# Moving the output bias of a fused expert MLP from a TensorE product to a VectorE add on the residual rows

**Profile.** How to read it: one execution, slowest core, us unless ns; L and a number is a source line. 1 busy time by engine, 2 the same in 40 slices (tenths; PEclk the granted TensorE clock), 3 DMA queues, 4 the chain that set the end, 5 groups by cost and what they waited for, 6 DMA issues and landing times.

```text
span 130.2 us, 2448 instructions
## 1 busy us (share of the span) xinstructions
PE 121.8 (94%) x773; PEld 106.1 (81%) x773; DVE 97.1 (75%) x323; ACT 72.7 (56%) x158; POOL 68.4 (53%) x127
## 2 busy tenths in 40 slices
PE   5989997799999999999999999999999999999950
PEld 5958886699988899999888999988889679796830
DVE  3089899975999998668898966776594649888471
ACT  4079985555239979872999644339892050222230
POOL 6258646067886765788875658876460200121030
PEclk9999999999999999999999999999999999999997
DMA  1799999982000000000000000000000000134036
GB/s 54 212 279 315 189 122 286 351 247 102 5 5 0 0 0 0 5 0 3 0 0 0 5 0 0 0 0 5 0 3 0 0 0 0 48 118 161 0 115 207
DMA packets 9709, 9.24 MB, mean 71 GB/s; under 512 B 1674, under 2 KB 9442, under 8 KB 9698
## 3 DMA queue, kind: packets, MB, share of 16 engines
q1 hardware_dynamic: 9426, 9.06, 24.6%
q10 hardware_dynamic: 272, 0.03, 0.2%
HBM read 7.00 MB, written 2.10 MB: 70 GB/s over the span
## 4 chain that ended last, share of the span: by engine, by line
PE 70%; DVE 17%; POOL 7%; issue 3%; ACT 0%; POOLq 0%; DVEq 0%
PE dn L925 29%; PE up L888 16%; PE tp L888 6%; PE up L821 4%; DVE xr L660 4%; PE misc L888 3%; POOL gs_n L336 3%; DVE h_lo L590 2%; PE tp L844 2%; PE tp L829 2%; DVE proj L645 2%; PE dn L910 2%; POOL gs_ne L337 2%; POOL rstd L345 2%; POOL gs_f L340 1%
## 5 line engine op out<-in xcount | busy, mean ns | idle before, releaser
L336 POOL TENSOR_TENSOR gs_n<-gs_row,half_pos 64x1 f32<-64x1 f32 x32 | 25.0, 782 | 25.1 <-DVE gs_row L553 24.6
L925 PE MATMUL dn<-wo_lo,h_hi 128*128 128x256 f32 x128 | 33.4, 292 | 0.1
L925 PE MATMUL dn<-wo_hi,h_hi 128*128 128x256 f32 x128 | 32.6, 284 | 0.9 <-DVE wo_hi L701 0.9
L925 PE MATMUL dn<-wo_hi,h_lo 128*128 128x256 f32 x128 | 32.5, 288 | 0.6 <-DVE h_lo L590 0.6
L925 PEld LDWEIGHTS dn<-wo_hi,h_hi 128*128 128x128 f32 x128 | 22.7, 189 | 1.5 <-ACT h_hi L401 1.1
L925 PEld LDWEIGHTS dn<-wo_lo,h_hi 128*128 128x128 f32 x128 | 22.7, 190 | 1.3 <-issue 1.3
L925 PEld LDWEIGHTS dn<-wo_hi,h_lo 128*128 128x128 f32 x128 | 22.4, 190 | 1.4 <-DVE h_lo L590 0.8
L345 POOL TENSOR_TENSOR rstd<-ve,half_neg 128x1 f32<-128x1 f32 x16 | 9.3, 584 | 21.6 <-DVE ve L617 20.4
L340 POOL TENSOR_TENSOR gs_f<-gs_ne,neg_two 64x1 f32<-64x1 f32 x31 | 18.6, 600 | 2.6
L888 PE MATMUL up<-xT_hi,wi_hi 128*128 128x512 f32 x40 | 15.7, 392 | 0.3 <-ACT wi_hi L437 0.3
L888 PE MATMUL up<-xT_lo,wi_hi 128*128 128x512 f32 x40 | 15.8, 395 | 0.1
(11 more groups left out here) (159 smaller groups left out, 242.3 us busy)
## 6 DMA issues: line engine op xcount, KB each, us to landing
xr<-in_x SPq DMA_DIRECT2D x4, 512.0 KB, 8.0
wo_raw<-in_L_cond_Wo SPq DMA_DIRECT2D x2, 1024.0 KB, 6.0
out<-xr SPq DMA_DIRECT2D x8, 256.0 KB, 2.2
wi_raw<-in_L_cond_Wi SPq DMA_DIRECT2D x4, 256.0 KB, 3.3
wi_raw<-in_L_cond_Wi SPq DMA_DIRECT2D x1, 1024.0 KB, 6.9
gb<-in_L_cond_gamma SPq DMA_DIRECT2D x2, 128.0 KB, 4.9
gb<-in_L_cond_beta SPq DMA_DIRECT2D x2, 128.0 KB, 6.6
w_sb<-in_L_cond_gate_w SPq DMA_DIRECT2D x1, 64.0 KB, 6.4
```

What stands on the lines that cost most here:

```text
L336: finish(g.tensor_tensor(gs_n[:, i:i + 1], d, half_pos[0:2 * R, :], ALU.pow))
L925: last = nc.tensor.matmul(dn[d % 2][:, 0:H], h[:, k, cut], w[:, b, k, :], start=False, stop=(n == len(order) - 1))
```

**Old kernel.**

| what | before |
|---|---|
| time, median of 3 runs | 133.7 us (131.97 to 133.74) |
| profiled execution: its time, its span | 132.0 us, 130.2 us |
| busy share of the span: TensorE, VectorE, ScalarE, GpSimd | 94%, 75%, 56%, 53% |
| share of the chain that ended last: TensorE, VectorE, GpSimd | 70%, 17%, 7% |
| VectorE busy in the up phases of blocks 1, 2, 3 | 10.45 of 10.91, 9.99 of 10.91, 7.99 of 10.90 us |
| TensorE busy in the same phases | 10.91, 10.91, 10.90 us |

**Task.**

```python
def _L0_cond_ref(input_tensor, expert_idx, Wi, bi, Wo, bo, gamma, beta):
    ...
    h = jax.nn.gelu(jnp.einsum('bsh,bhi->bsi', input_tensor, Wi_b) + bi_b[:, None, :], approximate=False)
    o = jnp.einsum('bsi,bih->bsh', h, Wo_b) + bo_b[:, None, :]
    r = o + input_tensor
    mu = jnp.mean(r, axis=-1, keepdims=True)
    var = jnp.mean(jnp.square(r - mu), axis=-1, keepdims=True)
    y = (r - mu) * jax.lax.rsqrt(var + LN_EPS)
    return y * g_b[:, None, :] + be_b[:, None, :]
    ...
x = _L0_cond_ref(x, itok_B_0_7, ...)
x = _L1_cond_ref(x, condB_safetyscore, ...)
return x
```

**Change tried.** From block 1 on the matmul for bo is left out, and the first matmul of a down tile on `h_hi` opens the accumulator. Once per block, behind the fifth up unit's work, VectorE adds bo, loaded to all 128 partitions in advance, to the four tiles of token rows in place; the transposes of these rows were taken earlier. Block 0 keeps the matmul, and the split now covers one expert's bo in place of two.

```diff
-        bo2 = sb("bo2", [2, B, H])
-        bo_hi2 = sb("bo_hi2", [2, B, H], F32R)
-        bo_mov = sb("bo_mov", [P, B, H], F32R)
+        bo2 = sb("bo2", [2, H])
+        bo_hi2 = sb("bo_hi2", [2, H], F32R)
+        bo_mov = sb("bo_mov", [P, H], F32R)
...
+        bo_rows = sb("bo_rows", [P, B, H])
...
-            for b in range(B):
-                sp.dma_start(bo2[:, b, :], bo[bass.ds(e[b], 1), :].to_broadcast([2, H])).then_inc(bo_in, 16)
+            sp.dma_start(bo2[:], bo[bass.ds(e[0], 1), :].to_broadcast([2, H])).then_inc(bo_in, 16)
...
             rows_of(1)
+            for b in range(B):
+                sp.dma_start(bo_rows[:, b, :],
+                             bo[bass.ds(e[b], 1), :].to_broadcast([P, H])).then_inc(bo_rows_in[b], 16)
...
             def bo_split():
 
-                dve.wait_ge(bo_in, 16 * B)
+                dve.wait_ge(bo_in, 16)
                 dve.wait_ge(consts, 4)
                 v.tensor_copy(bo_sta[0:2, :], bo_sgn[:].to_broadcast([2, P]))
                 link(v.tensor_copy(bo_hi2[:], bo2[:]))
-                v.scalar_tensor_tensor(out=bo_mov[0:2, :, :], in0=bo2[:], scalar=ident[0:2, 1:2],
+                v.scalar_tensor_tensor(out=bo_mov[0:2, :], in0=bo2[:], scalar=ident[0:2, 1:2],
                                        in1=bo_hi2[:].bitcast(F32), op0=ALU.mult, op1=ALU.subtract,
                                        reverse1=True).then_inc(bo_done, 1)
+
+            def rows_plus_bo(blk):
+
+                b = blk // BPS
+                if blk <= BPS:
+                    dve.wait_ge(bo_rows_in[b], 16)
+                dve.wait_ge(tx_done, KH * (blk + 1))
+                rows = xr[:, blk * TB:(blk + 1) * TB, :]
+                v.tensor_tensor(rows, rows, bo_rows[:, b, :].unsqueeze(1).to_broadcast([P, TB, H]), ALU.add)
...
+                    if blk >= 1 and it == 4:
+                        rows_plus_bo(blk)
...
-                nc.tensor.matmul(dn[d % 2][:, 0:H], bo_sta[:], bo_mov[:, b, :], start=True, stop=False)
+                if blk == 0:
+                    nc.tensor.matmul(dn[d % 2][:, 0:H], bo_sta[:], bo_mov[:], start=True, stop=False)
...
                     last = nc.tensor.matmul(dn[d % 2][:, 0:H], h[:, k, cut], w[:, b, k, :],
-                                            start=False, stop=(n == len(order) - 1))
+                                            start=(blk > 0 and n == 0), stop=(n == len(order) - 1))
```

More of the change, by code:

```diff
@@ L184, in cond_seq_kernel @@
         bo_done = sem("bo_done")
+        bo_rows_in = [sem(f"bo_rows_in{i}") for i in range(B)]
         bn_done = sem("bn_done")
```

**Forecast.** TensorE was taken to hold the chain from about 24 to 103 us, VectorE in block 0 and from 107 us. The sum 1.2 + 0.5 - 0.3 = 1.4 us less gave 132.3 us, range 130.7 to 133.6 us.

**After the run.** Slower: a run takes 1.5% more time than it did.

| | before | after |
|---|---|---|
| time, median of 22 runs each | 133.17 us | 135.0 us |
| ratio to before | | 1.0153, 95% interval 1.0105 to 1.0202 |
| profiled execution: its time, its span | 132.0, 130.2 us | 135.97, 133.9 us |
| TensorE, VectorE busy | 121.8, 97.1 us | 123.9, 99.7 us |
| share of the chain: TensorE, VectorE, GpSimd | 70%, 17%, 7% | 30%, 26%, 30% |

One run of 411.0 us after the change stands apart from all others and is not explained; the median does not feel it. Each ratio compares the fast runs of a kernel with the fast runs of the kernel before that were taken beside them, while the times are medians of all runs, so a ratio need not be the quotient of two times printed here.

What follows compares the result with a forecast made beforehand.

Steps and rivals of the forecast that it cites:

- Ten bo products at 0.12 us on TensorE's chain, 1.2 us: About 24 to 103 us: twelve bo matmuls go, ten count at their 0.12 us chain share, saving 1.2 us.
- Half of the bo split, 0.5 us: Block 0, VectorE on the chain: split instructions of 0.41 and 0.74 us fall by about half, saving 0.5 us.
- The two extra loads end long before their rows are used: Loads of bo rows for the adds: they finish long before use; no cost was put in the sum.
- The length of an add, 1.25 us: Three VectorE adds of 128x1024: about 1.25 us each, judged by the 128x512 subtraction at 0.68 us.
- The slack for the adds: Last h_lo: block 1's 1.4 us takes the add, block 2 gets 0.3 us new waiting, block 3 absorbs most.
- VectorE arrives there with a backlog: Block 2's last h_lo, ready at 73.27 us: VectorE backlogged, TensorE 0.6 us earlier; 0.3 us of new waiting allowed.
- The strongest way to the other side: VectorE, busy in block 1's up phase, passes each 1.25 us to TensorE through late h_lo: 3.7 against 1.7 us.

**Why the prediction was wrong.**

The prediction was 132.3 us, a gain of 1.4 us; the time was 135.0 us, 1.0153 of the time before. The main cause is the three adds on VectorE: with the adds left out and all else as changed the kernel took 132.55 us, 1.0033 of the time of the kernel before taken beside it, against 1.0153 with them.

- **Ten bo products at 0.12 us on TensorE's chain, 1.2 us: right.** Without the adds, blocks 1, 2 and 3 (up to VectorE's `g_hi`, where the tail begins) were 0.43, 0.43 and 0.24 us shorter than before, 1.10 us together. The share of the chain, not the 0.28 us duration, was the right price.
- **Half of the bo split, 0.5 us: right as far as it goes, and then lost.** The two instructions fell from 0.41 and 0.74 to 0.27 and 0.47 us, and TensorE's first h_lo matmul came 0.36 us earlier (23.79 against 24.15 us). But the transposes behind the second tile, which need a ScalarE copy, were only 0.11 us earlier (29.10 against 29.21 us), and block 1 began 0.09 us earlier, at 35.52 us.
- **"The two extra loads end long before their rows are used": true, and the wrong question.** They stand ahead of the second Wi load, whose split on ScalarE started at 26.50 us in place of 24.69 us. In five of the seven traces with the early loads TensorE then waited 0.3 to 1.7 us for a ScalarE copy behind that split; with the loads moved behind the Wi and x loads the split started at 23.38 us and block 1 at 34.64 us in one trace, and at 24.59 us and 35.40 us in another. The seven traces had block 0 at 35.52 to 37.18 us, the one before at 35.61 us. The whole times did not show a gain from moving the loads (1.0184 of the time before, interval 1.0108 to 1.0259).
- **The length of an add, 1.25 us: right,** 1.21 us measured.
- **The slack for the adds: this step failed.** I looked for the one consumer that the added time delays first, the last h_lo of a block, and allowed 0.3 us of new waiting there. In blocks 1 and 3 TensorE did not wait for it; in block 2 it idled for 0.21 us, and its first product behind the late h_lo came 0.55 us later into the block than without adds. But all that stands behind an add in VectorE's list comes later too: the Gram-Schmidt steps that VectorE and GpSimd take in turn, 1.09 us later for each of the first two adds, and with them `ln_sum` of block 2's first tile, the sum of accumulator and rows, which went from 76.27 to 77.70 us. ScalarE takes that tile's statistics ahead of the two copies that TensorE needs for the gate of the first sequence, and that path had no slack: before the change, too, the gate's first matmul started 0.14 us after the last copy, the delay seen wherever TensorE stands idle for it. After the change TensorE waited 1.54 us there. With only ScalarE's order turned, copies first, block 2 fell from 29.04 to 25.38 us with all adds in place, and the ratio to 1.0090.
- **"VectorE arrives there with a backlog": right, but charged at 0.3 us.** With the add of block 2 alone left out, TensorE still waited 1.25 us: of the 1.09 us that block 1's add put on the recurrence, 0.78 us was left when block 2's would have come, and TensorE, without its bo products, came some 0.7 us earlier to the wait. VectorE's idle time in the down phases, about 1 us per step, looked like slack and is the wait for GpSimd's half of each step, so a late recurrence makes up little in it.
- **The clock was not in the sum.** Behind the 1.54 us of idle time TensorE's matmuls started 0.21 us apart for a while, not 0.12 us, the lower of its two clock levels (1.2 and 2.4 GHz). From the gate's first matmul to the next block it took 8.38 us, and 6.90 us where dummy matmuls filled the wait and the clock stayed full: the clock cost 1.5 us, as much as the wait.
- **The strongest way to the other side named the right engine and the wrong road.** It had each add pass on to TensorE through h_lo, 3.7 us. The main road was ScalarE: of the 3.62 us by which block 2 with adds was longer than without, 0.55 us came through h_lo. So its 135.7 us lies near the measured time by luck. In block 3 h_lo showed up only where the wait for ScalarE was taken away: with the copies first and the loads later, that block took 21.57 us against 20.74 us without adds, and the kernel stayed at 1.0112.

What the adds cost is above all VectorE's time at that place. Other VectorE work of equal length there, which did not hold up GpSimd, gave 1.0116; the same adds in halves, in the down phase one block earlier, gave 0.9975 (interval 0.9866 to 1.0083, four runs).

It stays open why the kernel without adds was no faster, though 1.1 us ahead of the kernel before at `g_hi`. Two things are measured: its profiled tail ran at a lower clock and was 0.77 us longer, and the time outside the span was 0.3 us longer, for which no cause was tried. The tail's clock alone does not explain it: the runs with a mean granted clock of 0.99 or more took 131.78 us without adds (3 of 10) and 131.75 us before (11 of 19). Time lost in block 0 behind the early loads, of which this kernel's one trace shows little and others more, remains possible.

**What to carry to other kernels.**

Price a removed matmul by its share of the chain, and an added instruction by everything behind it in its engine's list: follow each consumer, over other engines too, to the place where the bound engine needs it, and read the slack there, less the time that a release takes. An engine's idle time is no slack when it waits for its partner in a serial recurrence. A saving on the bound engine uses up the slack of all that feeds it, and a wait that opens on TensorE can cost twice, once for the wait and once for the clock; and a load is judged by what stands behind it in the queue, not by when its own data is used.

**What the runs showed of the hardware that was not expected.**

- After 1.54 us without work the granted clock fell, about 1 us after TensorE had started again, and came back some 3 us later, which cost 1.5 us; two traces show it (8.38 and 8.36 us for work that took 6.87 to 6.91 us in seven others). After waits of 1.25 and 0.94 us, in two other kernels, it did not fall. The Trainium skill, "TensorE: Matmul & The Clock Gate", Part 1, says that the clock has a throttled default, half of full speed, and that activity of the engine releases it; the spacings of 0.21 and 0.12 us agree with these two levels.
- The end of the kernel ran at full or at a lower clock from run to run. Of 37 runs of the kernel before, taken beside the experiments, 24 had a mean granted clock of 0.99 or more, with a median of 131.8 us; the other thirteen had 133.5 us. After the change one run of 21 had such a clock, at 132.47 us (the run of 411.0 us left out); the other twenty had 135.0 us, so this shift is not the whole loss. Why the change shifts it was not tried.
- A VectorE add of two SBUF operands holds up GpSimd: a 0.22 us instruction took 1.31 us beside the 1.21 us add and 0.59 us beside a 0.68 us half. Beside VectorE work with one of its operands in PSUM it took 0.21 us. The Trainium skill, "SBUF — State Buffer", section "SBUF: two separate sides", says that the two engines share a port pair as an exclusive lock, which a VectorE instruction with two SBUF inputs takes against a GpSimd instruction that reads SBUF; the three durations agree.
- The time outside the span (time less span) had a median of 1.75 us before and 2.04 to 2.12 us in every kernel with the change, whatever its adds did.
